# One sequence of expert products, unrolled, and a reordered first half of z, in a fused LSTM, RNN, mixture and LSTM kernel

### Which function is being tuned?

```python
x = x + lstm(x, cond, L0)          # 256 steps, z = x@Wx + b + h@Wh, gates i f o g
x = x + rnn(x, cond, L1)           # 256 steps, h = tanh(x@Wx + b + h@Wh)
x = x + experts(x, cond, L2)       # below
x = x + lstm(x, cond, L3)          # as the first

# experts: L = 256, thirds of 85, 85 and 86 steps
w = top2(softmax(gate(means over time of x, cond)))          # weight per batch row and expert
mask[1, 85:170] = 0;  mask[2, :85] = 0                       # 4 experts
out = sum_e w[e] * mask[e] * (gelu(x @ ew1[e] + eb1[e]) @ ew2[e] + eb2[e])
out = out + gelu(x @ sw1 + sb1) @ sw2 + sb2                  # the shared expert, hidden size 1024
```

### Which lines change?

The loop over passes is gone: every engine's program is written out step by step. The expert products form one sequence over the 36 pairs of block and expert that the masks leave (`RUNS`); experts 1 and 2 are left out where a whole block is masked, and of a block masked in part only the unmasked steps are combined, in place of the multiplication by zero. Each step ("unit") takes as many of them as a cap of 3 products (first LSTM and drain) or 4 (second LSTM) leaves beside the step's other fillers. In the second LSTM the input products of the next block take slots 20 to 27, two a step, and the expert results of a block are loaded at slot 12 and combined from slot 14. In the recurrent step the products of the first half of h come in part after the products that end the first half of z.

```diff
+EARLY = 2
+PRODUCTS_SLOT_3 = 20
+LOAD_SLOT = 12
+COMBINE_SLOT = 14
+ROOM_FIRST = 3
+ROOM_SECOND = 4
...
+    MASKED = {1: SPANS[1], 2: SPANS[0]}
+    def served(c, e):
+        first, last = c * BLOCK, (c + 1) * BLOCK
+        if e in MASKED:
+            a, b_ = MASKED[e]
+            if a <= first < b_:
+                first = min(b_, last)
+            elif a < last <= b_:
+                last = max(a, first)
...
+    ACTIVE = [[e for e in range(NE) if served(c, e)[0] < served(c, e)[1]] for c in range(BLOCKS)]
+    RUNS = [(c, e) for c in range(BLOCKS) for e in ACTIVE[c]]
...
+    def other_products(u):
+        if u < DRAIN:
+            slot = u % BLOCK
+            return ((x_product_at(slot) is not None) + 2 * (slot % LAID == LAID - 1) + 2 * (slot == 2) +
+                    4 * (slot == 0 and u > 0))
+        if u < SECOND:
+            return 4 * (u == DRAIN)
+        slot = (u - SECOND) % BLOCK
+        return 2 * (x_products_3_at(slot) is not None) + 2 * (slot % LAID == LAID - 1) + (slot == 1)
+    def room(u):
+        return max((ROOM_FIRST if u < SECOND else ROOM_SECOND) - other_products(u), 0)
...
-    SLOW = Window([others_a(s) for s in range(EXPERTS_FROM, PASS)], 1)
-    FAST = Window([0] * (RNN_LAG - EXPERTS_FROM), 0)
-    IN_B = [Window([others_b(s) for s in range(SPREAD * c, SPREAD * (c + 1))], 1) for c in range(BLOCKS - PASSES)]
+    products_in = [[] for _ in range(UNITS)]
+    unit = 0
+    for n in range(MMS):
+        kind, q = items[n // MM_PER_ITEM]
+        c = RUNS[q // GPE][0]
+        unit = max(unit, BLOCK * (c + 1) + RNN_LAG)
+        while len(products_in[unit]) >= room(unit):
+            unit += 1
+        products_in[unit].append(n)
...
             def lstm_step(step, starts, slot):
-                for k in range(HALVES):
-                    pe.wait_ge(h_ready, HALVES * (step + starts - 1) + k + 1)
-                    for m in range(HALVES):
-                        zp = z_of(slot, m).rearrange("p g a b -> p g (a b)")
-                        for gate in range(GATES):
-                            c = gate_column(gate, m)
-                            for a in range(PARTS):
-                                last = mm(zp[:, gate], wh16[:, a, k, c:c + P], h16[:, k].rearrange("p a b -> p (a b)"),
-                                          False, k == a == 1)
-                        if k == 1:
-                            last.then_inc(z_ready, 1)
+                def products(k, m, gates):
+                    zp = z_of(slot, m).rearrange("p g a b -> p g (a b)")
+                    for gate in gates:
+                        c = gate_column(gate, m)
+                        for a in range(PARTS):
+                            last = mm(zp[:, gate], wh16[:, a, k, c:c + P], h16[:, k].rearrange("p a b -> p (a b)"),
+                                      False, k == a == 1)
+                    return last
+                pe.wait_ge(h_ready, HALVES * (step + starts - 1) + 1)
+                products(0, 0, range(GATES))
+                products(0, 1, range(EARLY))
+                pe.wait_ge(h_ready, HALVES * (step + starts - 1) + 2)
+                products(1, 0, range(GATES)).then_inc(z_ready, 1)
+                products(0, 1, range(EARLY, GATES))
+                products(1, 1, range(GATES)).then_inc(z_ready, 1)
...
-            with pe.Fori(1, PASSES) as i:
-                body_a(i)
-            body_a(PASSES)
+            for s in range(T + RNN_LAG):
+                n, slot = divmod(s, BLOCK)
```

More of the change, by code:

```diff
@@ L65, in cond_residual_kernel @@
     E, _, H = ew1.shape
-    assert D == HALVES * P and B == 8 and T % PASS == 0 and L0_Wh.shape == (D, GATES * D)
-    PASSES = T // PASS
+    assert D == HALVES * P and B == 8 and T % BLOCK == 0 and L0_Wh.shape == (D, GATES * D)
     BLOCKS = T // BLOCK
@@ L87, in x_product_at, with x_products_3_at, stores_before @@
         return (fill, r) if 0 <= fill < FILLS and r < 2 * HALVES else None
+    def x_products_3_at(slot):
+        fill, r = divmod(slot - PRODUCTS_SLOT_3, 2)
+        return (fill, (2 * r, 2 * r + 1)) if 0 <= fill < FILLS else None
+    MASKED = {1: SPANS[1], 2: SPANS[0]}
[7 more added lines that the diff above has]
+                last = max(a, first)
+            assert not first < a < b_ < last
+        return first - c * BLOCK, last - c * BLOCK
+    ACTIVE = [[e for e in range(NE) if served(c, e)[0] < served(c, e)[1]] for c in range(BLOCKS)]
+    RUNS = [(c, e) for c in range(BLOCKS) for e in ACTIVE[c]]
+    RUN_NO = {run: n for n, run in enumerate(RUNS)}
+    FIRST_RUN = [RUN_NO[c, ACTIVE[c][0]] for c in range(BLOCKS)] + [len(RUNS)]
+    GROUPS = len(RUNS) * GPE
+    def stores_before(e, c):
+        return sum(e in ACTIVE[b_] for b_ in range(c))
+    DRAIN = T
+    SECOND = T + RNN_LAG
+    UNITS = SECOND + T
+    def other_products(u):
[9 more added lines that the diff above has]
+        return max((ROOM_FIRST if u < SECOND else ROOM_SECOND) - other_products(u), 0)
     LAG = 3
+    MM_PER_ITEM = GROUP * HALVES
     items = []
@@ L97, in cond_residual_kernel @@
             items.append(("down", q - LAG))
-    MM_PER_ITEM = GROUP * HALVES
     MMS = len(items) * MM_PER_ITEM
[L101 to L133, removed]
@@ new lines, in cond_residual_kernel @@
+    unit = 0
[6 more added lines that the diff above has]
+        products_in[unit].append(n)
+    unit_of = {n: u for u, ns in enumerate(products_in) for n in ns}
+    begin = {it: unit_of[n * MM_PER_ITEM] for n, it in enumerate(items)}
+    end = {it: unit_of[(n + 1) * MM_PER_ITEM - 1] for n, it in enumerate(items)}
@@ new lines, in cond_residual_kernel @@
+    gelu_in = [[] for _ in range(UNITS)]
+    for q in range(GROUPS):
+        late = end["up", q] + 1
+        ok = late < begin["down", q] and (q + 2 >= GROUPS or late < begin["up", q + 2])
+        gelu_in[late if ok else end["up", q]].append(q)
+        assert end["up", q] < begin["down", q]
+    evac_in = [[] for _ in range(UNITS)]
+    for n in range(len(RUNS)):
+        last = end["down", GPE * (n + 1) - 1]
+        ok = n + 1 == len(RUNS) or last + 1 < begin["down", GPE * (n + 1)]
+        evac_in[last + 1 if ok else last].append(n)
@@ L148, in cond_residual_kernel @@
+    evac_unit = {n: u for u, ns in enumerate(evac_in) for n in ns}
+    assert all(evac_unit[FIRST_RUN[c + 1] - 1] < SECOND + BLOCK * (c - 1) + LOAD_SLOT - 1 for c in range(1, BLOCKS))
     ROWS = {}
@@ L320, in experts_a, with rnn_at, rnn_products_at @@
[L320 to L326, removed]
+        def rnn_at(s):
+            t = s - RNN_LAG
+            return (t % BLOCK, (t // BLOCK) % 2, t, t // BLOCK) if 0 <= t < T else None
+        def rnn_products_at(s):
+            n = s // BLOCK - 1
+            return (n % 2, n) if s % BLOCK == 0 and 0 <= n < BLOCKS else None
@@ L329, in cond_residual_kernel, with combined_before, loaded_before @@
         FIRST_H3 = 20
         RNN_START = 2
[L333 to L339, removed]
+        def combined_before(n):
+            return sum(len(ACTIVE[b_]) - 1 for b_ in range(n))
+        def loaded_before(n):
+            return 16 * sum(len(ACTIVE[b_]) for b_ in range(n))
@@ L402, in _ @@
             sp.dma_start(wh[:], L3_Wh.rearrange("(k p) n -> p k n", p=P)).then_inc(wh_in, 16)
[L404 to L427, removed]
-                body_a(i)
-            sp.wait_ge(xz_ps, FILLS * (BLOCKS + 1))
+            def store_experts(u):
+                for n in evac_in[u]:
+                    c, e = RUNS[n]
+                    if e == E:
+                        sp.wait_ge(y_shared, c + 1)
+                    else:
+                        sp.wait_ge(y_evac, HALVES * (n + 1))
+                    sp.dma_start(y_dram[c, 1 + e], y[:, e].rearrange("p t h b -> p (t h b)")).then_inc(expert_dma[e], 16)
@@ L431, in _ @@
+            for s in range(T):
+                if s % BLOCK == 0 and 0 < s < T - BLOCK:
+                    load_x(s // BLOCK + 1)
+                store_experts(s)
+            sp.wait_ge(xz_ps, FILLS * BLOCKS)
             sp.dma_start(wx[:], L3_Wx.rearrange("(k p) n -> p k n", p=P)).then_inc(wx_in, 16)
-            body_a(PASSES)
+            for s in range(DRAIN, SECOND):
+                store_experts(s)
             def load_block(n):
                 if n > 0:
[L437 to L440, removed]
+                    sp.wait_ge(x2_sum, combined_before(n))
+                for e in ACTIVE[n]:
+                    sp.wait_ge(expert_dma[e], 32 + 16 * stores_before(e, n + 1))
+                for e in ACTIVE[n]:
@@ L452, in _ @@
             load_block(0)
-            load_block(1)
             for s in range(T):
@@ L457, in _ @@
                     store(n - 1)
[L458 to L461, removed]
+                if slot == LOAD_SLOT and n + 1 < BLOCKS:
+                    load_block(n + 1)
+                store_experts(SECOND + s)
             store(BLOCKS - 1)
@@ L498, in lay_xz @@
             def lay_xz(parity, slot, lstm, steps):
```

(226 more changed lines are left out.)

185 lines of the change are left out of this document (25 added, 160 removed).

### What did one profiled run look like?

How to read it: one execution, slowest core, us unless ns; L and a number is a source line. 1 busy time by engine, 2 the same in 40 slices (tenths; PEclk the granted TensorE clock), 3 DMA queues, 4 the chain that set the end, 5 groups by cost and what they waited for, 6 DMA issues and landing times.

```text
span 1627.7 us, 58918 instructions
## 1 busy us (share of the span) xinstructions
PE 1393.1 (86%) x22023; PEld 1173.0 (72%) x22023; DVE 1181.9 (73%) x8461; ACT 627.2 (39%) x2735; POOL 111.7 (7%) x101
## 2 busy tenths in 40 slices
PE   5676879999999999999968989989898998947643
PEld 4465568887887878888857878868787887835443
DVE  4777867887888878887455676767767777687765
ACT  1223334444444444444322434434343443423332
POOL 0000000000000000000002020020201103020000
PEclk8555579999999999999988989989899998955555
DMA  8200000000000000001011000100101010010000
GB/s 302 70 2 9 2 2 9 16 10 24 3 16 16 10 17 9 16 10 41 14 53 34 27 32 19 41 15 15 47 15 41 22 41 15 15 47 2 3 8 8
DMA packets 25707, 44.58 MB, mean 27 GB/s; under 512 B 2800, under 2 KB 12868, under 8 KB 25412
## 3 DMA queue, kind: packets, MB, share of 16 engines
q1 hardware_dynamic: 25412, 40.70, 7.3%
HBM read 28.11 MB, written 12.58 MB: 25 GB/s over the span
## 4 chain that ended last, share of the span: by engine, by line
PE 71%; DVE 18%; issue 5%; ACT 4%; DMA 0%; SPq 0%; POOL 0%; DVEq 0%; ACTq 0%
PE z_half L471 28%; PE down L471 16%; PE up L471 15%; PE bulk L471 8%; DVE prod L923 3%; DVE zs L917 3%; PE z_rnn L471 3%; DVE h L946 2%; DVE cell L929 2%; DVE h_seq L941 2%; ACT cell L742 2%; ACT tanh_c L749 1%; DVE h L942 1%; DVE o_scaled L934 1%; DVE rnn_zt L977 1%
## 5 line engine op out<-in xcount | busy, mean ns | idle before, releaser
L471 PEld LDWEIGHTS z_half<-h,wh 128*128 128x128 f16 x16384 | 478.3, 98 | 321.5 <-DVE h L946 262.7
L471 PE MATMUL z_half<-h,wh 128*128 128x16 f16 x16384 | 502.1, 171 | 183.0 <-DVE h L946 174.0
L742 ACT ACTIVATE cell<-zs 128x32 f32<-128x32 f32 x1024 | 219.5, 230 | 716.7 <-DVE zs L917 716.4
L917 DVE TENSOR_REDUCE zs<-z_half 128x32 f32<-128x64 f32 x1024 | 218.0, 224 | 293.2 <-PE z_half L471 287.9
L471 PE MATMUL up<-x,up_w 128*128 128x256 f32 (+1 forms) x1280 | 342.9, 396 | 6.2 <-POOL x L1241 6.2
L471 PE MATMUL down<-hid,down_w 128*128 128x256 f32 x1280 | 338.8, 391 | 0.0
L471 PEld LDWEIGHTS up<-x,up_w 128*128 128x128 f32 x1280 | 240.7, 195 | 35.7 <-issue 6.3
L471 PEld LDWEIGHTS down<-hid,down_w 128*128 128x128 f32 x1280 | 239.4, 193 | 29.4
L749 ACT ACTIVATE tanh_c<-cell 128x8 f32<-128x8 f32 x1024 | 209.8, 205 | 126.5 <-DVE cell L929 95.1
L923 DVE SCALAR_TENSOR_TENSOR prod<-cell 128x16 f32<-128x16 f32 x1024 | 195.3, 191 | 33.6 <-ACT cell L742 8.9
L946 DVE TENSOR_TENSOR h<-h_seq,h 128x8 f16<-128x8 f32 x1024 | 185.5, 181 | 22.1 <-issue 1.2
(11 more groups left out here) (114 smaller groups left out, 738.2 us busy)
## 6 DMA issues: line engine op xcount, KB each, us to landing
expert_out<-y SPq DMA_DIRECT2D x40, 256.0 KB, 2.0
wh<-expert_out SPq DMA_DIRECT2D x40, 256.0 KB, 3.6
up_w<-in_L_cond_ew_dram SPq DMA_DIRECT2D x4, 1024.0 KB, 13.2
down_w<-in_L_cond_ew_dram SPq DMA_DIRECT2D x4, 1024.0 KB, 12.3
x_rows<-in_x_dram SPq DMA_DIRECT2D x18, 128.0 KB
wh<-in_L_cond_Wh_dram SPq DMA_DIRECT2D x2, 1024.0 KB, 5.7
wx<-in_L_cond_Wx_dram SPq DMA_DIRECT2D x2, 1024.0 KB, 6.1
out_dram<-out_rows SPq DMA_DIRECT2D x16, 128.0 KB
```

The source lines that it names most:

```text
L471: return nc.tensor.matmul(out_ap, lhsT, rhs, start=start, stop=stop, skip_group_check=True)
L742: nc.scalar.activation(cell[:, m, 1:1 + GATES].rearrange("p g b -> p (g b)"), zs[:, m].rearrange("p g b -> p (g b)"), ACT.Tanh, scale=gate ...
L917: nc.vector.reduce_sum(zs[:, m], z_of(slot, m).rearrange("p g a b -> p g b a"), AX_X).then_inc(zs_ready, 1)
```

### How long did it take before?

| | us |
|---|---|
| median of 3 runs | 1628.73 |
| lowest and highest | 1624.71, 1628.86 |
| profiled execution, its own time | 1629.63 |
| span of the profiled execution | 1627.7 |

### Faster or slower?

New time over old: 0.9522, so faster.

The changed kernel takes 1549.86 us (median of 4 runs, 1547.47 to 1552.68) against 1628.8 us before: 0.9522 of the time, 95% interval 0.9499 to 0.9544. The prediction was 1541 us, range 1508 to 1574.

A forecast was written before the change was run, and what follows sets the result against it. TensorE was taken to bound the kernel until the second LSTM's expert products run out, then the cell recurrence. 1629 - 25 - 17 - 2 - 41 = 1544, a little less with the reordering: 1541 us, range 1508 to 1574.

The forecast's parts named there:

- The second LSTM: 41 us off, 202 steps at 2.84 and 54 at 2.55: Second LSTM: about 202 steps with 4 fillers at 2.84 us, then 54 at 2.55; 711 us against 752, 41 off.
- The drain and the gate: 17 and 2 us off: Drain: 33 three-product steps at about 1.9 us, 62 against 79 us, 17 off; gate section: one combination less, 2 off.
- The first LSTM: 25 us off, the loop's returns included: First LSTM's 192 expert steps: some 2.73 us with 3.4 fillers; with 3, recurrence needs about 2.6; 25 us off.
- The reordered recurrent products give 0 to 0.04 us a step: Recurrent steps: first half of z four products (0.12 us) earlier, second still needing all 32; gain 0 to 0.04 us each.
- A clock fall in the second LSTM's expert steps: Second LSTM's expert steps: thin fillers drop the clock to 0.50, about 1900 us in all; slower given 0.04.

### Why was the prediction nearly right, and where a step of it failed?

The main cause of the measured 79 us is lighter and more even steps on TensorE. Between the recurrent products of a step TensorE works off "fillers", above all expert products; up to a number that the recurrence hides they cost next to nothing, and the next one costs about its full length. In the second LSTM a step with four fillers takes 2.62 us, hardly more than one without any at about 2.5 (that at the lower clock), and a fifth adds 0.43. With the same products packed as densely as before into the second LSTM's first 180 steps, and not one product more, the changed kernel lost 26.4 us. With 128 products issued twice in their steps it lost 39.2. Both are one price counted in two ways, and don't add up. Beside it, the loop alone was worth 18.0 us, by writing it out in the kernel before, and the reordered recurrent products cost 6.6.

The 128 products fewer come off the first LSTM (about 400 after 480) and the drain (96 after 160); the second LSTM has 14 more (654 after 640). So most of the 37 us won in the second LSTM come from where the products stand and not from their number: the kernel before had 51 steps of about 3.05 us among the first 202 there, the changed one has 1, and 50 times 0.43 is 21 of the 37. Another 14 lie in fewer and shorter steps of over 3.3 us (24 before, 17 after), nearly all of which stand at GpSimd operations or right behind them.

Point by point:

- *The second LSTM: 41 us off, 202 steps at 2.84 and 54 at 2.55.* Right as a mean: 36.8 us, 202 steps at 2.81. A plain step with four fillers takes 2.62; the long steps at GpSimd operations, which the forecast did not name, raise the mean to 2.81. The last 53 took 2.73, since two steps with the last block's combination took 5.63 and 6.75 us.
- *The drain and the gate: 17 and 2 us off.* Right: 18.7 and 2.2 us. TensorE, full before (19.99 of 20 us), had idle time there afterwards (16.77 of 20): with 64 products fewer the RNN's own chain began to count, and the median step of the drain fell from 2.45 to 1.62 us.
- *The first LSTM: 25 us off, the loop's returns included.* 19.9 measured, from other parts than the prediction thought. It put a step at 2.73 us before and 2.6 after; the traces have 2.83 and 2.73 on average. Writing out the loop of the kernel before, alone, took 18.0 us off the whole, 14.4 of it here. The prediction named the returns without a price and put the gain on fillers; from the loop written out to the changed kernel with the old order of the recurrent products this stretch gained 16 us (526.7 to 510.7), most likely the fillers' part, as the masking put back on GpSimd cost nothing here, and the reorder took 10.5 back.
- *The reordered recurrent products give 0 to 0.04 us a step.* This step failed. It holds for steps without fillers only (2.52 before, 2.48 after, median of the last 53). In the 191 steps with the RNN the reorder costs 0.055 us each: with the old order put back alone the kernel took 1543.25 us, 6.6 less than the changed one. The prediction had the first half of z four products earlier, the second half no later, as it still needs all 32 products. But the four products that moved behind the wait for the second half of h had filled that wait. Without them TensorE stood there (0.069 us from the 12th product's start to the 13th's, 0.025 with the old order), the first half of z came only 0.04 us earlier, and the second half came 0.06 us later. VectorE sums both halves before it goes on to the RNN's operations and the gate product, so the RNN's first operation started 0.51 us after the first of these sums instead of 0.40, and the step grew.
- *GpSimd's work* was left out of the sum. With the masking multiplications and whole-block combinations put back the kernel took 1557.49 us, so some 7.6 us of the gain were theirs by the medians (2.9 between the profiled executions). That is 16.6 of the 28.9 us of work that GpSimd lost; what the rest gave, three combinations in the second LSTM among it, is not measured.
- *A clock fall in the second LSTM's expert steps*, the way to a slower kernel, did not come: the granted clock over 900 to 1400 us was 0.95 to 1.00.

The change also leaves out the input products of a ninth block, which the loop computed for nothing (32 instructions fewer on the page). No gain shows where they stood: steps 224 to 254 took 84.7 us before with the loop written out and 85.8 us in the changed kernel, 85.2 with the old order.

That the sum came so close (1544 forecast before the reorder, 1549.86 measured) is in part luck: the reorder had the wrong sign, and the loop and GpSimd, left unpriced or out, made up for it. No run kept all 1280 products under the caps, so what fewer products alone gave in the first LSTM and the drain is not separated from their more even spread.

### What carries over to other kernels?

Where small matmuls fill the waits of a recurrence, count fillers by the step, not by the stretch: up to what the chain hides they are nearly free, and each one beyond it costs about its full length (0.43 us here). A cap for every step can gain with no work removed (26.4 us here). Bringing one half's result forward gains only if the other half doesn't come later for it, or nothing waits for that: here the products moved back had covered a wait, and the consuming engine takes both halves before it goes on. A loop over long unrolled bodies can cost microseconds at its entry and at each return, which showed here as "issue" with no releaser.

### What did the runs show of the hardware that was not expected?

A GpSimd operation can hold up a small VectorE operation for about its whole length. In the changed kernel, the timeline of GpSimd and VectorE at a combination of expert results:

```profile
944.85 0.17 DVE L929 TENSOR_TENSOR h_seq<-o_scaled,tanh_c 128x8 f32<-128x8 f32 x1
944.89 1.26 POOL L359 TENSOR_TENSOR part<-wh,wb 128x512 f32<-128x512 f32 x1 [65.88 <-DMA wh<-expert_out]
944.93 1.25 DVE L930 TENSOR_TENSOR h<-o_scaled,tanh_c 128x8 f16<-128x8 f32 x1
...
946.22 0.17 DVE L934 TENSOR_TENSOR h<-h_seq,h 128x8 f16<-128x8 f32 x1
```

The product h, 0.16 us elsewhere, took 1.25, and ended when GpSimd's multiplication did. The Trainium skill, "SBUF — State Buffer", section "Who interferes with whom", says that a VectorE instruction with two SBUF inputs contends with a GpSimd instruction that reads SBUF. The Trainium skill, "SBUF — State Buffer", section "Summary: rules for kernel authors", adds that the second one to issue is blocked until the first finishes; the trace agrees, with 1.25 us beside 1.26. A combination of three or four experts so makes two or three steps of some 3.5 to 7.6 us in the second LSTM.

It has a second price. After such a stall TensorE had waited 3.68 us, and it ran at the lower clock for some products (changed kernel, timeline of TensorE, then the window around it):

```profile
859.85 1.06 PE L462 MATMUL z_half<-h,wh 128*128 128x16 f16 x32 [3.68 <-DVE h L934]
...
861.76 2.77 PE L462 MATMUL up<-x,up_w 128*128 128x256 f32 x6
```

```profile
854.00:866.00 12.00, 8.32 (x98) 6.79 (x95) 8.49 (x34) 2.94 (x12) 5.10 (x4) 0.72 0.01 1
```

The six instructions took 2.77 us there; six like them took 1.46 shortly before the stall (at 852.10). The window's granted clock of 0.72 is a mixture of 2.4 and 1.2 GHz.

The loop's entry and returns cost more than their late starts in the trace before had suggested: 18.0 us for a loop of three passes, against 8 to 14 expected. A part not counted there is the clock: behind the return's wait of 2.77 us the granted clock was 0.72 over 6 us, and the RNN's eight input product instructions took 3.66 us; with the loop written out the clock there was 1.00 and the eight took 1.97. The Trainium skill, "Runtime: NRT & Kernel Launch", section "Instruction fetch mechanics", says that a taken branch to code outside the fetched pages stalls until that code is fetched. The 2.77 us of "issue" on TensorE at a return, gone with the loop, agree with it; no run here shows the fetch itself.
